# Moving weight coding, activation sums and output-weight preparation between engines in a fused attention and Strassen feed-forward kernel

### What is the reference?

```python
xn = layernorm(x)                                    # x: 16384 x 1024, f32
# attention branch; it takes the normalized x
key, value, query = xn @ Wk + bk, xn @ Wv + bv, xn @ Wq + bq
kp = tanh(key   @ Wkp + bkp) * phase_scale
qp = tanh(query @ Wqp + bqp) * phase_scale
# prefix sums within chunks of 64 tokens
mem_real = cumsum64(value * cos(kp)); mem_imag = cumsum64(value * sin(kp))
retrieved = (mem_real * cos(qp) + mem_imag * sin(qp)) / sqrt(D)
attn = xn + (layernorm(retrieved) * ln_g + ln_b) @ Wo + bo     # the norm is folded into Wo
# feed-forward branch; k0, k1, k2 are boolean, True is +1 and False is -1
h = relu(s0 * concat(xn, -xn) @ pm1(k0)) * 2         # 2048 -> 4096
h = relu(s1 * h @ pm1(k1)) * 2                       # 4096 -> 4096
ffn = s2 * h @ pm1(k2)                               # 4096 -> 1024
out = x + attn + ffn
```

### What was edited?

The int16 turn count becomes int32 (the bound tile now shares the second half of its bytes, which two new waits order). The bound product is written as two instructions without a broadcast operand. The scaling of the raw output weight moves from VectorE to ScalarE, and its mean subtraction from VectorE to GpSimd. The four quadrants of a Strassen block's weights are coded by ScalarE, one instruction each (2x - 1), where VectorE did them in two integer instructions. T1 and T2 of group 0's layer 1 move from VectorE to GpSimd.

```diff
-    n16 = sb("n16", [128, 2, 512], I16, o)
-    o += 2048
+    n32 = sb("n32", [128, 2, 512], I32, o)
+    bnd = sb("bnd", [128, 2, 512], BF16, o + 2048)
+    o += 4096
...
 # TensorE
-            if nm in ("P1", "P2"):
-                e.wait_ge(r_code, 2 * i + 1)
-            elif nm == "P4":
-                e.wait_ge(r_code, 2 * i + 2)
+            if nm in ("P1", "P2", "P4"):
+                e.wait_ge(r_code, 4 * i + {"P1": 1, "P4": 3, "P2": 4}[nm])
...
 # ScalarE
             if u + 1 < NU:
                 v_evac(u + 1)
+            if U_BIAS <= u < U_BIAS + 3:
+                for kc in range(3 * (u - U_BIAS), min(3 * (u - U_BIAS) + 3, 8)):
+                    e.activation(wor[:, kc, :], wor[:, kc, :], AF.Identity, scale=col("lng", kc)).then_inc(r_wog, 1)
...
+        def code(i, quads):
+            g = parity(i)
+            for q in quads:
+                if q == "A22":
+                    e.wait_ge(d_w22[i % 3], 16 * (i // 3 + 1))
+                    w = w22[i % 3][:]
+                else:
+                    e.wait_ge(d_wg[g], 16 * (sum(parity(j) == g for j in range(i)) + 1))
+                    w = wg[g][:, {"A11": 0, "A12": 1, "A21": 2}[q], :]
+                e.activation(w, w.bitcast(U8), AF.Identity, scale=2.0, bias=col("neg"),
+                             saturate=False).then_inc(r_code, 1)
...
             if t + 1 < NT:
                 mean_of(t + 1)
+            if t == 1:
+                code(0, ("A11", "A21", "A22", "A12"))
...
             copy_out("P1", i0)
             copy_out("P5", i0)
+            code(i0 + 1, ("A11", "A21", "A22", "A12"))
...
                     relu_to("C12", i)
+                    if i % NP != 15:
+                        code(i + 2, ("A11", "A21"))
                     relu_to("C22", i)
                     if is_l1(i + 1):
                         copy_out("P5", i + 1)
+                    if i % NP != 15:
+                        code(i + 2, ("A22", "A12"))
                     relu_c21(i)
+                    if i % NP == 15:
+                        code(i + 2, ("A11", "A21", "A22", "A12"))
                 else:
+                    if i % NP < NP - 2:
+                        code(i + 2, ("A11", "A21", "A22", "A12"))
...
                 for n in range(2, 32):
                     relu_l0(n)
+                    if n in (4, 6, 8, 10):
+                        code(NP, (("A11", "A21", "A22", "A12")[n // 2 - 2],))
...
 # VectorE
-            e.tensor_scalar(n16[:], t, col("psn", c), None, op0=ALU.mult).then_inc(r_turns, 1)
+            if u >= 2:
+                e.wait_ge(r_scan, u - 1)
+            e.tensor_scalar(n32[:], t, col("psn", c), None, op0=ALU.mult).then_inc(r_turns, 1)
             e.wait_ge(r_turns, u + 1)
-            e.scalar_tensor_tensor(t, t, col("psn", c), n16[:], op0=ALU.mult, op1=ALU.subtract).then_inc(r_red, 1)
+            e.scalar_tensor_tensor(t, t, col("psn", c), n32[:], op0=ALU.mult, op1=ALU.subtract).then_inc(r_red, 1)
...
-            e.tensor_tensor(bnd[:], vb[u % 2][:, None, :].to_broadcast([128, 2, 512]), cs[u % 2][:, 0, :, :],
-                            op=ALU.mult).then_inc(r_bound, 1)
-            e.wait_ge(r_bound, u + 1)
+            e.wait_ge(r_red, min(u + 2, NU))
+            for i in range(2):
+                e.tensor_tensor(bnd[:, i, :], vb[u % 2][:], cs[u % 2][:, 0, i, :], op=ALU.mult).then_inc(r_bound, 1)
+            e.wait_ge(r_bound, 2 * u + 2)
...
-            if U_SUM < u < U_SUM + 4:
-                emptied(e, ("wosum",))
-                full(e, ("q", u + 1))
-                for kc in range(3 * (u - U_SUM) - 3, min(3 * (u - U_SUM), 8)):
-                    e.tensor_tensor(wo[:, kc, :], wor[:, kc, :], wsum[:], op=ALU.add).then_inc(r_woc, 1)
             memory(u)
-            if U_BIAS <= u < U_BIAS + 2:
-                full(e, ("wobias",))
-                for kc in range(4 * (u - U_BIAS), 4 * (u - U_BIAS) + 4):
-                    e.tensor_scalar(wor[:, kc, :], wor[:, kc, :], col("lng", kc), None, op0=ALU.mult).then_inc(r_wog, 1)
...
-        def code(i):
-            g = parity(i)
...
-            e.tensor_scalar(w, w, 7, PM1, op0=ALU.logical_shift_left, op1=ALU.bitwise_xor).then_inc(r_code, 1)
...
-            if n == 13:
-                code(0)
-            if n in (17, 19, 21, 23):
...
-                sum_t1(0, 0, *sum_batches(0, 0)[(n - 17) // 2])
             if n == 24:
                 weight_sums(0)
-            if n in (25, 27, 29):
...
-                sum_t2(0, 0, *sum_batches(0, 0)[(n - 25) // 2])
         residual(31)
-        sum_t2(0, 0, *sum_batches(0, 0)[3])
...
 # GpSimd
+            if U_SUM <= u < U_SUM + 3:
+                emptied(e, ("wosum",))
+                full(e, ("q", u + 2))
+                for kc in range(3 * (u - U_SUM), min(3 * (u - U_SUM) + 3, 8)):
+                    e.tensor_tensor(wo[:, kc, :], wor[:, kc, :], wsum[:], op=ALU.add).then_inc(r_woc, 1)
...
+        emptied(e, ("l0", 0, 31))
+        for kc0, kc1 in sum_batches(0, 0):
+            b12 = h1[:, kc0:kc1, 512:1024]
+            e.tensor_tensor(b12, b12, h1[:, kc0:kc1, 0:512], op=ALU.subtract).then_inc(r_t1, 1)
         weight_sum("S3", 0)
-        weight_sum("S4", 0)
+        full(e, ("o", 1, 7))
+        for b, (kc0, kc1) in enumerate(sum_batches(0, 0)):
+            e.wait_ge(r_t1, b + 1)
+            e.tensor_tensor(T2s[:, kc0:kc1, :], h1[:, 16 + kc0:16 + kc1, 512:1024], h1[:, kc0:kc1, 512:1024],
+                            op=ALU.subtract).then_inc(r_t2, 1)
+            if b == 0:
+                weight_sum("S4", 0)
```

More of the change, by code:

```diff
@@ L30 @@
 TURN = 6.283185
-PM1 = 0xB8B8B8B8 - (1 << 32)
 H2_SCALE = 1.0 / 256.0
@@ L251, in build @@
     vb = [sb(f"vb{i}", [128, 512], BF16, o + 1024 * i) for i in range(2)]
-    o += 2048
-    bnd = sb("bnd", [128, 2, 512], BF16, o)
     o += 2048
@@ L281, in build @@
                                  (0, 2048, 22528, 24576, 26624, 28672))}
-    C = dict(bv=0, bkp=8, bqp=16, psn=24, lng=32, bo=40, s=48, eps=52, eps2=53, hpi=54)
+    C = dict(bv=0, bkp=8, bqp=16, psn=24, lng=32, bo=40, s=48, eps=52, eps2=53, hpi=54, neg=55)
     def col(nm, i=0):
@@ L600, in v_evac @@
             if u >= 2:
-                e.wait_ge(r_bound, u - 1)
+                e.wait_ge(r_bound, 2 * u - 2)
             e.activation(vb[u % 2][:], bank(key), AF.Identity, bias=col("bv", c)).then_inc(drained[U[key][1]], 1)
@@ L893, in residual @@
                                    op0=ALU.add, op1=ALU.add).then_inc(r_acc, 1)
-        def code(i):
-            g = parity(i)
-            e.wait_ge(d_wg[g], 16 * (sum(parity(j) == g for j in range(i)) + 1))
-            w = wg[g][:].rearrange("p a n -> p (a n)").bitcast(I32)
-            e.tensor_scalar(w, w, 7, PM1, op0=ALU.logical_shift_left, op1=ALU.bitwise_xor).then_inc(r_code, 1)
-            e.wait_ge(d_w22[i % 3], 16 * (i // 3 + 1))
-            w = w22[i % 3][:].bitcast(I32)
-            e.tensor_scalar(w, w, 7, PM1, op0=ALU.logical_shift_left, op1=ALU.bitwise_xor).then_inc(r_code, 1)
         def weight_sums(i):
@@ L906, in weight_sums @@
             e.wait_ge(r_s34, 2 * i + 1)
-            e.wait_ge(r_code, 2 * i + 2)
+            e.wait_ge(r_code, 4 * i + 3)
             e.tensor_tensor(wg[g][:, 2, :], wg[g][:, 2, :], w22[i % 3][:], op=ALU.add, saturate=False).then_inc(r_s12, 1)
@@ L985, in dve_prog @@
                 variance(n // 8 + 1)
-            if n == 13:
-                code(0)
-            if n in (17, 19, 21, 23):
-                if n == 17:
-                    emptied(e, ("l0", 0, 31))
-                sum_t1(0, 0, *sum_batches(0, 0)[(n - 17) // 2])
             if n == 24:
                 weight_sums(0)
-            if n in (25, 27, 29):
-                if n == 25:
-                    full(e, ("o", 1, 7))
-                sum_t2(0, 0, *sum_batches(0, 0)[(n - 25) // 2])
         residual(31)
-        sum_t2(0, 0, *sum_batches(0, 0)[3])
         def period(i):
@@ L1007, in period @@
                         sum_t3(0, 0, *b)
-                code(i + 1)
             if j == 15:
@@ L1033, in period @@
                     sum_t4(gr, 1, *b)
-            if j < NP - 2 and j != 15:
-                code(i + 2)
             combine("P7", i)
@@ L1041, in period @@
                 combine("P5", i + 1)
-            if j == 15:
-                code(i + 2)
             if not l1:
@@ L1049, in dve_prog @@
             if gr:
-                code(i0)
                 full(e, ("P7", i0 - 1))
-                e.wait_ge(r_code, 2 * i0 + 1)
+                e.wait_ge(r_code, 4 * i0 + 2)
                 e.tensor_tensor(ws[1][:, 1, :], wg[1][:, 0, :], wg[1][:, 2, :], op=ALU.subtract,
@@ L1056, in dve_prog @@
                 e.wait_ge(r_s12, 2 * i0 + 2)
+                e.wait_ge(r_code, 4 * i0 + 4)
                 e.tensor_tensor(ws[1][:, 2, :], wg[1][:, 1, :], ws[1][:, 0, :], op=ALU.subtract,
@@ L1129, in weight_sum @@
             if nm == "S3":
-                e.wait_ge(r_code, 2 * i + 1)
+                e.wait_ge(r_code, 4 * i + 2)
```

(2 more changed lines are left out.)

### What does the profiler show before the change?

One profiled execution on the slowest core, in us unless ns is written; L12 is line 12 of the kernel. 1 busy time (PEld: TensorE's weight loads), 2 busy tenths in 40 slices (PEclk: granted clock), 3 DMA queues, 4 the chain that ended last, 5 costly groups with the idle time before them and its releaser, 6 DMA issues.

```text
span 1625.7 us, 19837 instructions; the slowest of 8 cores (1614.0 to 1625.7 us)
## 1 busy us (share of the span) xinstructions
PE 1527.0 (94%) x7184; PEld 685.2 (42%) x7184; DVE 936.1 (58%) x749; ACT 430.1 (26%) x541; POOL 599.5 (37%) x356
## 2 busy tenths in 40 slices
PE   4899999799896999999999899999999999999899
PEld 1444444344342444444444344444444444444344
DVE  3239999789887543553454752844543553454743
ACT  0247776466510111211211000332211211211000
POOL 3104556545201322322323335785323322323331
PEclk9999999899997999999999999999999999999999
DMA  9942225212043121121133855442121121123852
GB/s 196 156 117 38 42 40 91 45 27 33 27 130 111 55 72 47 61 72 51 57 98 97 243 139 134 77 73 53 62 71 46 62 72 48 60 98 98 249 130 78
DMA packets 72382, 140.33 MB, mean 86 GB/s; under 512 B 5984, under 2 KB 45536, under 8 KB 72160
## 3 DMA queue, kind: packets, MB, share of 16 engines
q1 hardware_dynamic: 44352, 90.81, 17.1%
q0 software_dynamic: 25632, 39.86, 15.4%
q10 hardware_dynamic: 2304, 8.39, 1.3%
HBM read 125.15 MB, written 28.57 MB: 95 GB/s over the span
## 4 chain that ended last, share of the span: by engine, by line
PE 66%; DVE 13%; issue 9%; DMA 8%; ACT 2%; SPq 1%; DVEq 0%; POOL 0%; ACTq 0%; POOLq 0%
PE ps L538 53%; PE ps L435 8%; DVE mem L832 4%; DVE bnd L827 2%; DMA wkp_sb<-w_kp 2%; PE ps L413 2%; DVE n L819 2%; DMA accb<-acc_d 2%; PE ps L405 1%; PE ps L462 1%; DMA wg<-k12t 1%; DMA h_d<-st 1%; DMA accb<-x_fm 1%; DVE wo_sb L850 1%; SPq L1229 1%
## 5 line engine op out<-in xcount | busy, mean ns | idle before, releaser
L538 PE MATMUL ps<-h_sb,wg 128*128 128x512 f16 x1792 | 407.4, 381 | 11.3 <-DVE po L882 10.2
L1140 POOL TENSOR_TENSOR ws<-wg,ws 128x2048 fp8e4<-128x2048 fp8e4 x39 | 149.8, 3840 | 527.8 <-DVE ws L912 527.8
L538 PE MATMUL ps<-t_sb,ws 128*128 128x512 f16 x1280 | 293.6, 383 | 8.2 <-DVE accb L976 8.2
L963 DVE TENSOR_TENSOR X<-ps,X 128x512 f32<-128x512 f32 x96 | 65.7, 684 | 380.7 <-PE ps L538 380.7
L538 PEld LDWEIGHTS ps<-h_sb,wg 128*128 128x128 fp8e4 x1792 | 175.7, 98 | 225.8 <-issue 16.6
L435 PE MATMUL ps<-xn_sb,w 128*128 128x512 f16 x1024 | 231.0, 381 | 7.6 <-POOL w L1092 5.3
L1135 POOL TENSOR_TENSOR ws<-wg 128x2048 fp8e4<-128x2048 fp8e4 x39 | 149.5, 3833 | 134.9 <-DVE wg L899 101.9
L538 PEld LDWEIGHTS ps<-t_sb,ws 128*128 128x128 fp8e4 x1280 | 126.2, 99 | 162.8 <-issue 15.0
L1092 POOL TENSOR_TENSOR w<-k0r 128x1024 fp8e4<-128x1024 fp8e4 x64 | 147.8, 2311 | 71.7 <-DMA k0r<-k0b 60.7
L538 PE MATMUL ps<-t_sb,w 128*128 128x512 f16 x640 | 146.3, 382 | 10.6 <-DVE X L963 7.1
L435 PEld LDWEIGHTS ps<-xn_sb,w 128*128 128x128 fp8e4 x1024 | 98.9, 98 | 134.8 <-issue 20.2
(11 more groups left out here) (106 smaller groups left out, 1360.0 us busy)
## 6 DMA issues: line engine op xcount, KB each, us to landing
wg<-k12t SPq DMA_DIRECT2D x40, 768.0 KB, 4.5
h_d<-st SPq DMA_DIRECT2D x30, 384.0 KB, 2.8
w<-k12t SPq DMA_DIRECT2D x40, 256.0 KB, 4.8
xt<-x_tm SPq DMA_DIRECT2D x16, 512.0 KB, 13.2
k0r<-k0t POOLq DMA_DIRECT2D x64, 128.0 KB, 2.7
k0r<-k0b POOLq DMA_DIRECT2D x64, 128.0 KB, 2.8
acc_d<-ob SPq DMA_DIRECT2D x8, 1024.0 KB, 4.2
accb<-acc_d SPq DMA_DIRECT2D x16, 512.0 KB, 5.9
```

Source lines behind the costliest of these rows:

```text
L538: mm = e.matmul(ps, lhsT=w[:, kc, :], rhs=operand(nm, i, kc), start=(kc == 0 and nm in ("P1", "P2", "P5")), stop=(kc == 15), skip_group_ch ...
L963: e.tensor_tensor(x[:], bank(key), x[:], op=ALU.add).then_inc(drained[U[key][1]], 1)
L1140: e.tensor_tensor(ws[g][:, 2, :], a12, ws[g][:, 0, :], op=ALU.subtract, saturate=False).then_inc(r_s34, 1)
```

### What were the times without the change?

| what | us |
|---|---|
| time, median of 3 runs | 1632.2 (1632.18 to 1634.09) |
| the profiled execution's own time | 1627.22 |
| its span, slowest core | 1625.7 |
| TensorE busy | 1527.0 |
| VectorE busy | 936.1 |
| GpSimd busy | 599.5 |
| ScalarE busy | 430.1 |

### Faster or slower?

New time over old: 1.0155, so slower.

The changed kernel takes 1658.8 us (median of 4 runs: 1655.6 to 1660.1 us in three, 1791.8 us in one), the kernel before 1632.2 us: 1.0155 times as long, 95% interval 1.0134 to 1.0176. It is slower by about 25 us where 41 us less were forecast. Ratios leave out runs in which a die shows a lower clock; in two of the experiments some executions with two slower cores remain, which makes their intervals wide, so there the times of the other executions and the traces of the other cores are told.

What follows compares the result with a forecast made beforehand. TensorE was expected to set the pace in most attention units and the steady Strassen periods. Gains of 24 (attention), 14 (output projection) and 3 us (layer changes) made 1632 less 41, about 1591 us, between 1572 and 1612.

Steps and rivals of the forecast that it cites:

- The rewritten attention step: Attention stretch: four-byte turn count and two plain products shorten VectorE's chain; 24 us gain together with the output weight's move.
- VectorE sheds both preparations of the output weight: Attention stretch: ScalarE and GpSimd take this work; part of the 24 us gain, with 12 us staying lost.
- 14 us come back in the output projection: In the 100 us from 450 us on, 25 us were lost to VectorE; moving coding and two sums returns 14.
- The layer changes, without VectorE's coding, give 3 us: At the layer changes, VectorE losing the coding was to gain perhaps 3 us.
- The steady Strassen periods are bound by TensorE and give nothing: In the steady Strassen periods TensorE sets the pace, so the change gains nothing there.
- The strongest way to slower: ScalarE's 160 codings delay bank copies, 1.8 us in each of 38 periods, 68 us: about 1659 us; slower had chance 0.07.

### Why was the prediction wrong?

The main cause: VectorE's instructions with two inputs in on-chip memory, and some with one, as its integer coding, stand still while a GpSimd instruction runs, and the change both moved work to GpSimd and took away an order that kept GpSimd out of VectorE's way. The number that shows it: a residual step of the output projection took 3.9 us beside GpSimd's sums and 0.74 us alone, and when only these sums were cut into quarters, still on GpSimd, that stage was 11.9 us shorter. The kernel took 1658.8 us where 1591 were forecast and 1632.2 were measured before.

- *The rewritten attention step (four-byte turn count, bound product as two instructions) shortens VectorE's chain per unit, so that TensorE sets the pace* (part of a forecast gain of 24 us). This step failed: the units grew from 9.74 to 10.00 us, the later ones from 9.08 to 9.15 us. The forecast read the means of the groups, 2.1 us for the reduction and 1.4 us for the broadcast product, as the price of a two-byte operand and of a broadcast. The timeline shows that both are waits: the reduction takes 1.28 us at its shortest and 2.84 us beside a GpSimd subtraction, with either width, and the broadcast product takes 0.68 us when GpSimd is idle, less than the two plain ones (0.76 us). What the new form added was a second instruction and a wait for VectorE's own reduction, since the turn count now shares bytes with the bound tile: 3.61 us became 3.88 us from reduction to scan. With the attention step alone put back, the attention stretch went from 329.1 to 322.0 us; before it was 320.6.
- *VectorE sheds both preparations of the output weight* (the rest of those 24 us). This step failed too. VectorE did shed 22 us of work (12.9 and 8.9 us of busy time), but GpSimd's part took 21.4 us there, and VectorE waited beside it, two bound products taking 7.45 us in one unit. GpSimd also issues the loads of the value weight: one of them came behind three of its subtractions (8.97 us), and TensorE waited 7.5 us for it; whether that cost time beside VectorE's waits is not shown. The stretch gained nothing: with the attention step alone put back it was still 1.4 us longer than before. The output weight was not put back alone, so that these 1.4 us are its price is a difference and not a measurement.
- *14 us come back in the output projection, since GpSimd and ScalarE have time for T1, T2 and the coding.* This step failed: 11.7 us were lost. GpSimd had the time, but five of its eight sums, of about 4.3 us each, held a residual step, 3.9 against 0.74 us. With T1 and T2 alone back on VectorE the projection was 9.1 us shorter; with the sums left on GpSimd but cut in four it was 11.9 us shorter, 74.4 us where the kernel before has 74.6 us. ScalarE's coding ahead of the fourth square (of the attention output, which the variance waits for) is a smaller matter: moving it behind made the projection about 2.7 us shorter.
- *The layer changes, without VectorE's coding, give 3 us.* This step failed in sign. With the coding alone on ScalarE the kernel was 12.6 us slower than before, about 3 us of it in the projection and the rest at the two layer changes, where TensorE's waits grew from 17.9 to 27.3 us. GpSimd's weight sum S3 had waited for a coding that stood behind the T4 sums in VectorE's program; freed, it ran on them, and they took 11.04 us in place of 7.36 us. One wait that put S3 behind the T4 sums again brought back 10.9 us.
- *The steady Strassen periods are bound by TensorE and give nothing.* This held: 234 matmuls in 50 us against 233. So most of the largest relief of VectorE, 162 us of coding in all, could gain nothing.
- *The strongest way to slower: ScalarE's codings delay bank copies, 1659 us.* The time came out there by chance, the mechanism did not. A coding took 1.99 us, near the 1.8 us that were put in, but TensorE waited only 3.2 us for ScalarE's copies, 1.8 us before. With all codings on ScalarE and S3 held back the time was 1632.2 us, against 1630.6 us of the kernel before on that chip.

The parts are 7.1 us for the attention step, 1.4 us for the output weight, 9.1 us for T1 and T2 and 12.6 us for the coding, 30 us together against 25 us (by the ratio) to 28 us (by the spans) for the whole. Some are times of stages and some of whole kernels; how far they overlap was not taken apart.

A row of the profile before could have warned. From its timeline, VectorE's coding of the same tile, twice:

```profile
461.13 0.96 DVE L899 TENSOR_SCALAR wg<-wg 128x1536 int32<-128x1536 int32 x1 [2.59 <-DMA wg<-k12t]
...
536.07 3.83 POOL L1140 TENSOR_TENSOR ws<-wg,ws 128x2048 fp8e4<-128x2048 fp8e4 x1 [10.79 <-DVE ws L912]
...
536.44 4.27 DVE L899 TENSOR_SCALAR wg<-wg 128x1536 int32<-128x1536 int32 x1
```

It takes 0.96 us alone and 4.27 us beside S4; the mean over all 40 is 3.64 us, so most of the 145.5 us that count as VectorE's busy time there is waiting. The same operation with two durations, and a GpSimd row that ends 0.8 us before the longer one does, is how such a wait looks: it is shown as busy time and not as idle time.

### What carries over to other kernels?

Before work is moved between VectorE and GpSimd, compare the shortest with the mean duration of VectorE's instructions; where they differ, look which GpSimd instruction ends just before, since work on GpSimd can come back as waits of VectorE. Where it must run there, short instructions cost less than long ones here (the sums cut in four), and in the steady Strassen periods, where TensorE set the pace, VectorE's waits cost nothing. An engine's program order also orders others: when work leaves an engine, list what its place there held back, and keep that order with a wait.

### What did the runs show of the hardware?

- The wait of a VectorE instruction goes by what is left of the running GpSimd instruction: the residual step took 0.74 us alone, 1.04 us beside pieces of 512 elements and 3.95 us beside instructions of 2,048.
- Some instructions with one input wait too: the integer coding took 0.96 us alone and 4.27 us beside GpSimd, the turn count 0.75 and up to 2.63 us.
- It goes the other way too: in the run with the coding alone on ScalarE, S3 beside the T4 sums took 4.74 us instead of 3.83.
- A bound product of 1,024 two-byte elements with a broadcast operand took 0.68 us, 0.76 us as two without: the broadcast did not slow it.
- ScalarE codes 2,048 bytes per partition to fp8 in 1.99 us, GpSimd subtracts 2,048 two-byte elements in about 4.3 us, VectorE in 1.22 us when GpSimd is idle.
